# A graph network of two layers: layer norm between the layers feature-major through a centred weight, source table ahead of the destination table

### Which function is being tuned?

```python
x = layernorm(x + relu(sum over relations r of
        segment_sum(x[src] * norm, dst | r) @ W_rel[r]  + h_bias + x @ loop_weight))
# layernorm(x) = (x - mean(x)) / sqrt(var(x) + 1e-5), over the 128 features

x_src, x_dst = x[src], x[dst]
e = (x_dst - x_src) @ theta_w.T + x_src @ phi_w.T
e = relu(batchnorm(e) over the edges); e = relu(batchnorm(e @ fc1_w.T))
x = layernorm(x + relu(x + segment_mean(e, dst)))
```

### Which lines change?

The layer norm between the layers no longer goes node-major first. ACC keeps relu(sums) + x, feature-major, in place: for that x is kept transposed, in XT (the memory of X), which ScalarE writes in the first pass in place of xT. h_bias is added with the loop product. Since subtracting the mean is a linear map, a matrix `center` (the identity, less 1/128 everywhere) stands in for it, and `ctab` holds center, and center times both weight blocks of thph. One product of a window of ACC with `ctab[:, 0:128]` gives the centred rows node-major, one with `ctab[:, 128:256]` the source table but for the scale, one with `ctab[:, 256:384]` the destination table but for the scale.

1. *Source table and X.* For each step u TensorE makes the centred rows and the source table into one of three pairs of PSUM banks, 2 * (u % 3) and the next (`centred`). ScalarE squares the centred rows with a sum along the features (`squares`), VectorE makes variance plus eps, ScalarE the root, VectorE the reciprocal; ScalarE scales the table window by window into bst, VectorE scales the centred rows into X. VectorE's residuals (relu and add) run three steps ahead.
2. *Destination table, behind it.* TensorE multiplies into banks 6 and 7 (`dst_tables`), ScalarE scales into xT (`scaled_a`), VectorE splits from there (`split_a`).
3. *Stores and waits.* SP stores all of btab, then all of atab. GpSimd waits for the stores of btab only; the copies L572 are gone. SP itself waits for atab ahead of the digits.
4. *Start.* x is loaded window by window into xn, between the loads of the edge types; TensorE waits for it at the transpose. ScalarE's wait for x is gone, and a Sqrt of one column stands at the top of its program.
5. The last step of the node stages has 2 windows in place of 4.

```diff
+            act.activation(small[:, 60:61], ones[:, 0:1], ACT.Sqrt)
             act.wait_ge(edges_in["src"], 48)
...
-            act.wait_ge(x_in, 32)
             act.sem_inc(z_copied, 2)
             def copy_z(g, h, use):
-                act.activation(xn[:, h, 0:D], win(X, g), ACT.Copy).then_inc(xwin_ready, 1)
...
-                        act.activation(xT[:, h, 0:D], PS[:, 7, 0:P], ACT.Copy).then_inc(xwT_ready, 1)
+                        act.sem_inc(xw_free, 1)
+                        act.activation(XT[:, bass.ds(g * TNODES, TNODES)], PS[:, 7, 0:P], ACT.Copy).then_inc(xwT_ready, 1)
...
+            def squares(u, s):
+                take(act, cb_ps)
+                for w in windows_of(u):
+                    v = u * WPB + w
+                    ins = act.activation(square[:, u % 3, w, :], PS[:, 2 * (u % 3), w * D:(w + 1) * D], ACT.Square,
+                                         accum_out=ssq[:, bass.ds(v, 1)])
+                ins.then_inc(squares_ready, 1)
+            def src_tables(u, s, use):
+                if not last(u, NBU):
+                    squares(u + 1, 1 - s)
...
+                take(act, var_ready)
+                act.activation(ln_mv[:, at_u, 1], ln_mv[:, at_u, 0], ACT.Sqrt).then_inc(sd_ready, 1)
+                take(act, r_ready)
...
+                for w in range(n):
+                    ins = act.activation(bst[:, s, w * D:(w + 1) * D], PS[:, 2 * (u % 3) + 1, w * D:(w + 1) * D], ACT.Copy, scale=ln_r[:, bass.ds(u * WPB + w, 1)])
...
+            def scaled_a(u, s, use):
+                take(act, a_ps)
+                take(act, as_free)
+                for w in windows_of(u):
+                    ins = act.activation(xT[:, s, w * D:(w + 1) * D], PS[:, 6 + s, w * D:(w + 1) * D], ACT.Copy,
+                                         scale=ln_r[:, bass.ds(u * WPB + w, 1)])
...
+            def centred(u, s, use):
+                take(pe, xres_ready)
+                take(pe, cb_free, 2)
+                for w in windows_of(u):
+                    for half in range(2):
+                        mm = pe.matmul(PS[:, 2 * (u % 3) + half, w * D:(w + 1) * D], ACC[:, bass.ds((u * WPB + w) * TNODES, TNODES)],
+                                       ctab[:, half * D:(half + 1) * D], start=True, stop=True, skip_group_check=True)
+                mm.then_inc(cb_ps, 1)
...
+            def residual0(u):
+                cols = bass.ds(u * (WPB * TNODES), len(windows_of(u)) * TNODES)
+                dve.scalar_tensor_tensor(out=ACC[:, cols], in0=ACC[:, cols], scalar=0.0, in1=XT[:, cols],
+                                         op0=ALU.max, op1=ALU.add).then_inc(xres_ready, 1)
+            def normalise0(u, s, use):
...
+                take(dve, squares_ready)
+                step(dve.tensor_scalar(ln_mv[:, at_u, 0], ssq[:, at_u], 1.0 / D, EPS, ALU.mult, ALU.add))
+                dve.sem_inc(var_ready, 1)
+                if u + 3 < NBU:
+                    residual0(u + 3)
+                take(dve, sd_ready)
+                step(dve.reciprocal(ln_r[:, at_u], ln_mv[:, at_u, 1]))
+                dve.sem_inc(r_ready, 1)
+                for w in range(n):
+                    v = u * WPB + w
+                    ins = dve.tensor_scalar(win(X, v), PS[:, 2 * (u % 3), w * D:(w + 1) * D], ln_r[:, bass.ds(v, 1)], None, ALU.mult)
...
-                take(dve, a_ps)
+                take(dve, as_ready)
...
-                step(dve.tensor_copy(hi, ps))
-                step(dve.tensor_tensor(res, ps, hi, ALU.subtract))
+                step(dve.tensor_copy(hi, a_s))
+                step(dve.tensor_tensor(res, a_s, hi, ALU.subtract))
...
-            pool.wait_ge(tabs_done, 1)
+            pool.wait_ge(bst_out[0], 16 * (NBU - NBU // 2))
+            pool.wait_ge(bst_out[1], 16 * (NBU // 2))
```

More of the change, by code:

```diff
@@ L361, in by_pairs, with windows_of @@
             body(n - 1, 0, n // 2)
+        def windows_of(u):
+            return range(NW - WPB * u + 1 if last(u, NBU) else WPB)
         def first_use(use):
@@ L460, in _ @@
             sp.wait_ge(rows_out, 16 * 6)
[L461 to L470, removed]
@@ L482, in _, with first_pass @@
[L482 to L486, removed]
+            def first_pass(g, h, use):
+                take(sp, xw_free)
+                if last(g, NG):
+                    sp.dma_start(xn[0:LASTN, h, 0:D], x[(NW - 1) * TNODES:N, :]).then_inc(x_in[h], 16)
+                else:
+                    sp.dma_start(xn[:, h, 0:D], x[bass.ds(g * TNODES, TNODES), :]).then_inc(x_in[h], 16)
+                    if h == 0:
+                        take(sp, typ_free)
+                        if last(use + 1, NC):
+                            load_types(NC - 1, [ROW, LEDGE])
+                            sp.sem_inc(typ_in, 2 * 16)
+                        else:
+                            load_types(use + 1, [ROW] * TPC)
@@ new lines, in _, with store_b @@
+            sp.sem_inc(xw_free, 2)
+            first_pass(0, 0, 0)
+            first_pass(1, 1, 0)
+            with sp.Fori(1, NG // 2 - 1) as i:
+                first_pass(2 * i, 0, i)
+                first_pass(2 * i + 1, 1, i)
+            for g in range(NG - 3, NG):
+                first_pass(g, g % 2, g // 2)
+            def store_b(u, s, use):
+                n = len(windows_of(u))
+                take(sp, bst_ready)
+                sp.dma_start(btab[bass.ds(u * (WPB * TNODES), n * TNODES), :].rearrange("(w p) d -> p w d", p=P),
+                             bst[:, s, 0:n * D].rearrange("p (w d) -> p w d", w=n)).then_inc(bst_out[s], 16)
@@ L687, in one @@
                         basis_product(1, False)
-                    take(pe, xwin_ready)
+                    reached(pe, "pe", x_in[h], 16 * (use + 1))
                     take(pe, loop_done)
@@ L898, in _ @@
+            by_pairs(act, NBU, scaled_a)
             act.sem_inc(e_free, CPG)
@@ L954, in _, with copy_sums @@
             by_pairs(act, NG, relu_e2)
-            turned_sums(0.0)
+            def copy_sums(u, s, use):
+                if not first_use(use):
+                    take(act, accw_ps)
+                act.activation(xT[:, s, :], ACC[:, bass.ds(u * (WPB * TNODES), WPB * TNODES)], ACT.Copy).then_inc(accw_ready, 1)
+            by_pairs(act, NBU, copy_sums)
+            take(act, accw_ps, 2)
             take(act, var_ready)
@@ L1240, in split_a @@
+            for u in range(3):
+                residual0(u)
+            for u in range(NBU):
+                normalise0(u, u % 2, u // 2)
             def split_a(u, s, use):
-                if not last(u, NBU):
-                    send_normal(u + 1, 1 - s, use + s)
-                take(dve, a_ps)
+                n = len(windows_of(u))
+                take(dve, as_ready)
                 if not first_use(use):
                     reached(dve, "dve", ast_out[s], 16 * use)
-                ps = PS[:, 4 + s, :].rearrange("p (w d) -> p w d", w=WPB)
```

155 lines of the change are left out of this document (68 added, 87 removed).

### What did one profiled run look like?

One profiled execution on the slowest core, in us unless ns is written; L12 is line 12 of the kernel. 1 busy time (PEld: TensorE's weight loads), 2 busy tenths in 40 slices (PEclk: granted clock), 3 DMA queues, 4 the chain that ended last, 5 costly groups with the idle time before them and its releaser, 6 DMA issues. The chain is left out here.

```text
span 2799.4 us, 48564 instructions
## 1 busy us (share of the span) xinstructions
PE 2137.6 (76%) x11161; PEld 1669.8 (60%) x11162; DVE 1196.3 (43%) x3288; ACT 692.1 (25%) x997; POOL 1868.4 (67%) x2429
## 2 busy tenths in 40 slices
PE   3867677676767655688888888888887997999991
PEld 3766666676766645445555555454543336999980
DVE  4534344444343446444444444444445772111116
ACT  3211111111111122111111111111113555666650
POOL 6777777777777721677777777777771006999970
PEclk7988888888888967555555555555557998999995
DMA  5222222222222203333333333333336773333321
GB/s 141 68 68 67 60 67 68 67 60 68 67 67 60 56 17 98 111 112 124 112 124 112 124 112 123 113 123 115 120 118 212 274 280 112 131 134 134 135 90 46
DMA packets 120508, 300.24 MB, mean 107 GB/s; under 512 B 34397, under 2 KB 71282, under 8 KB 101632
## 3 DMA queue, kind: packets, MB, share of 16 engines
q1 hardware_dynamic: 63216, 145.36, 15.8%
q0 software_dynamic: 50176, 102.86, 14.2%
q10 hardware_dynamic: 7056, 51.38, 4.6%
HBM read 235.97 MB, written 63.51 MB: 107 GB/s over the span
## 5 line engine op out<-in xcount | busy, mean ns | idle before, releaser
L563 POOL DMA_INDIRECT G<-in_x,srcT x784 | 745.3, 951 | 252.6 <-issue 181.6
L581 POOL DMA_INDIRECT G<-btab,srcT x784 | 739.8, 944 | 248.8 <-issue 179.8
L654 PE MATMUL PS<-BIG,G 128*128 128x192 f32 x1568 | 362.4, 385 | 282.6 <-PEq L56 280.6
L739 PE MATMUL PS<-ident,G 128*128 128x128 f32 x1568 | 398.5, 435 | 187.0 <-PEq L56 165.4
L654 PEld LDWEIGHTS PS<-BIG,G 128*128 128x128 f32 x1568 | 303.2, 223 | 316.5 <-issue 315.4
L739 PEld LDWEIGHTS PS<-ident,G 128*128 128x128 f32 x1568 | 346.8, 325 | 203.6 <-issue 203.4
L1278 DVE TENSOR_SCALAR ohT<-PS,node_col 80x512 bf16<-80x512 f32 x196 | 146.4, 747 | 531.2 <-DVEq L56 531.2
L598 POOL TENSOR_SCALAR BIG<-iota_w,BIG 128x80 f32<-128x80 f32 x784 | 360.7, 481 | 18.6 <-POOLq L56 15.4
L859 ACT ACTIVATE BIG<-PS 128x768 f32<-128x768 f32 x196 | 158.8, 810 | 776.0 <-ACTq L56 776.0
L908 ACT ACTIVATE BIG<-PS 128x512 f32<-128x512 f32 x196 | 117.0, 597 | 874.3 <-ACTq L56 874.3
L1101 DVE SCALAR_TENSOR_TENSOR BIG<-PS,dst0T,BIG 128x192 f32<-128x192 f32 x784 | 323.0, 414 | 9.9 <-DVEq L56 3.7
(11 more groups left out here) (169 smaller groups left out, 1768.2 us busy)
## 6 DMA issues: line engine op xcount, KB each, us to landing
BIG<-spill SPq DMA_DIRECT2D x98, 1024.0 KB, 4.7
spill<-BIG ACTq DMA_DIRECT2D x49, 1024.0 KB, 4.5
G<-in_x,srcT POOLq DMA_INDIRECT x784, 2.5
G<-btab,srcT POOLq DMA_INDIRECT x784, 2.5
typ_i<-in_edge_type SPq DMA_DIRECT2D x97, 128.0 KB
BIG<-atab SPq DMA_DIRECT2D x196, 60.0 KB, 1.9
atab<-BIG SPq DMA_DIRECT2D x13, 384.0 KB, 2.6
btab<-bst SPq DMA_DIRECT2D x13, 256.0 KB, 2.3
```

Of the source, the lines that this page charges most:

```text
L563: nc.gpsimd.indirect_dma_start(out=G[:, g % 2, t, :], out_offset=None, in_=x, in_offset=bass.IndirectOffsetOnAxis(ap=srcT[:, TPG * g + t:T ...
L581: nc.gpsimd.indirect_dma_start(out=G[:, g % 2, t, :], out_offset=None, in_=btab[:, :], in_offset=bass.IndirectOffsetOnAxis(ap=srcT[:, TPG ...
L654: mm = pe.matmul(PS[:, 2 * c + q // 2, (q % 2) * ZW:(q % 2 + 1) * ZW], G[:, h, TPC * k + q, :], soh[:, p, TPC * c + q, :, :].rearrange("p ...
L739: pe.matmul(PS[:, 2 + k, q * TILE:(q + 1) * TILE], G[:, h, TPC * k + q, :], ident[:, :], start=(q == 0), stop=False, skip_group_check=True)
```

### What were the times without the change?

| | us |
|---|---|
| median of 3 runs | 2803.44 (2800.98 to 2803.85) |
| the profiled execution | 2801.31 |
| its span, first to last instruction | 2799.4 |
| first pass, first gather to last addition to ACC | 11.8 to 1019.2 |
| between the passes, to the first gather from btab | 1019.2 to 1131.8 |
| second pass, to the end of GpSimd's gathers | 1131.8 to 2110.2 |
| two passes over stored edges, last layer norm | to 2799.4 |

### What did the forecast say?

GpSimd's gathers bound both edge passes, with the layer-norm gap between them on the path. 6.2 us at the start plus 40.4 at the 33rd gather took 2801.3 to 2754.7; 2.1 on top gave 2757 us, range 2740 to 2777.

### Faster or slower?

The edit saved 1.6% of the run time.

Median of eight runs each, on one chip: 2801.87 us before (2800.98 to 2803.85), **2756.81 us after** (2754.49 to 2757.76). The ratio is 0.9837, with an interval of 0.9826 to 0.9847: 45.1 us faster, where 2757 was forecast. The profiled execution took 2758.13 us, its span 2755.9.

The account below looks back on a forecast made before the run.

Parts of the forecast that it names:

- The hole: Second pass: after 32 source-table gathers fill G, GpSimd stalls about 14 us until the lookup frees its first quarter.
- Start: First pass: earlier table load gains 1.28 us, TensorE no longer waiting for x gains 4.9; together 6.2 us.
- The pause at 53 us: First pass: GpSimd's 5.24 us wait with G full goes, less the normal pause of 0.30; 4.9 us gained.
- some 11 us earlier: First pass: TensorE's first product, at 54.99 before, starts that much sooner, once it no longer waits for x.
- The source table: Between the passes: thirteen steps, limit 3.7 us each; first gather 58.4 us behind the last addition, where it was 112.6.
- The limit of 3.75 for TensorE at its lower clock: Source table: at the slow clock TensorE needs 3.75 us a step and a wait, so 3.7 was taken as limit.
- rival 2: Source table: ScalarE is the bound, small operations cost 0.54, steps 4.9 us, all 14 us later: 2771 us; chance 0.10.
- The split: Destination table on VectorE: 3.5 us a step, twelve steps and a short one 44 us, done at +100.7.
- From the last split to the first quarter of G: Destination table's store to digits load 2.8 us, then 4.8, about 2 and 1.7 through the lookup: free at +112.1.
- The hole's end: Second pass: the 33rd gather starts at +112.2 us where it was at 152.6, a gain of 40.4 us.
- Port: Fill of G: gathers beside 24 fast casts lose 0.28 us each, 7 us in all, hidden inside the stall: zero.
- rival 4: Lookup pass: with G full, TensorE's period stays above 5.0 us and the backlog remains; at 5.4, 2835 us; chance 0.02.

Follow-up runs that it names:

- experiment 1: Changed kernel with the dropped wait put back: GpSimd's first gather of the second pass waits for both tables' stores; 2787.11 us.
- experiment 2: Changed kernel with the first source-table gather delayed: by memsets 2764.53 and 2771.83 us; by waiting for the destination table's third or fifth store 2756.93 and 2759.17 us.
- experiment 4: Changed kernel without its early Sqrt: 2758.79 us; kernel before with only the window loads of x: 2797.32 us.

### Why was the prediction right, and where its terms were off?

The mechanism was the forecast's: the source table early, 32 gathers, one hole that ends with the destination table, and the rest unchanged but for 1 to 3 us. The hole was to be about 14 us and was 14.15. The terms are less exact than the total, and that the total came within 0.2 us of 2757 is luck. The forecast was 2754.7, and 2.1 us were put on top since the median of three runs lay that far above the profiled execution. The median of eight lies 0.6 above it (2801.87), which would have given 2755.3. The gain itself was 45.1 us where the sum had 46.6. The terms:

- **Start.** Predicted 6.2, measured 3.6 in this trace. The pause at 53 us is gone, the 4.9 of the sum. TensorE starts at 47.98, four microseconds later than "some 11 us earlier" had it, which is just enough: the gather at 53.45 follows with the normal 0.30. At the first gather 0.8 was gained and not 1.28 (11.02 for 11.79): src's rows landed some 0.5 later than in the trace of before (ScalarE's copy, with no table load ahead of it, starts at 5.66; before, that load started at 5.13). The sum had nothing for the rest: the 784 gathers took 1.7 us longer in all, 1.0 of it the first, which began inside a VectorE operation on dst (2.22 us where it had taken 1.17), and the last addition came 0.4 later behind the last gather. 4.9 + 0.8 - 1.7 - 0.4 = 3.6. How gather and operation fall together differs from run to run: the first gather took 1.17 to 2.17 in the others. In the other traces with the changed start and the early Sqrt the whole gain was 3.6 to 5.2.
- **The source table.** Predicted +58.4, measured +53.3. ScalarE sets the step: its copies of the first step start at 1025.37 and those of the eleventh at 1060.06, ten steps of 3.47, not 3.7; two shorter ones end the table. That is 3.5 of the 5.1 us; the first step's copies ended 1.1 earlier (+11.0 for +12.1), and from the last copy to the gather it took 2.9, not 3.4. The limit of 3.75 for TensorE at its lower clock did not apply: its granted clock was 1.00 from 1025 to 1062. The old stretch's 0.71 said nothing of a loop with other waits. The squares were sized nearly right, 0.26 apart where 0.3 was taken; rival 2 (0.54 each) is out.
- **The split.** Predicted 3.5 a step and 44 in all, measured 3.53 (1067.86 to 1106.69 over eleven steps) and 44.3. The average hides two kinds of step: 3.1 to 3.5, and 3.9 to 4.1 for every second one from the fourth on (1077.67 to 1081.79). The long ones are those in which VectorE's loop over pairs of steps turns: its queue's rows for the turn (L361) lie in each of them, and between the steps stand 1.1 to 1.3 us there, 0.35 to 0.7 in the others. The store of two steps before is not the reason. The one for the cast at 1081.79 was issued 4.2 us ahead of it and had landed at 1080.09, and with no gather beside it (experiment 1) the same steps took 3.9 to 4.1:

```profile
1077.61 0.39 SPq L502 DMA_DIRECT2D atab<-BIG  x1
```

- **From the last split to the first quarter of G.** Predicted 2.8 + 8.5 = 11.3, measured 12.8 (1112.20 to 1125.02). The step that failed is the landing of the window load, taken as "about 2" and then 1.7 to ScalarE. The rows for the whole stretch were there: 1131.11 to 1142.59 is 11.5 before, and 10.5 after. A chain that exists before is to be read end to end, not put together from guesses.
- **The hole's end.** The last split ends at +96.6 for +100.7, 4.1 less; the chain behind it took 1.5 more, and from ScalarE's copy to the gather 0.5 more: +110.1 for +112.2, 2.1 less. The start gave 2.6 less. So the errors cancel, and at the 33rd gather 46.1 us stand against the 46.6 of the sum.
- **Port.** 7 us predicted on the fill: the fill took 41.75 (1068.83 to 1110.58) where 31 intervals of 1.249 make 38.7, so 3.0. The operations that cost it are not the casts alone (last section). No gather of the fill took more than 1.28, 0.34 above its usual 0.94. It is hidden, as said; experiment 2 shows that a delay of 11.4 us is too.
- **Backlog** (rival 4). After the hole ScalarE's copies come 3.97 apart (1125.02, 1128.99), below GpSimd's 5.0, and no gather waits again.
- **After the second pass.** The last gather of the pass started 45.5 us earlier, GpSimd's first row of the last pass over the stored edges 42.6, the end of the span 43.5. Between the second pass and that row GpSimd stands for 215.7 us before, 215.0 with the start alone, and 216.5 to 219.3 in the changed kernel and its eleven variants. So it costs 1 to 3 us and comes with the new layer norm and tables; why is open. The sum had zero for it.

The changed parts by their own worth: start 3.5 us (experiment 4), dropped wait 30.3 with the rest in place (experiment 1), faster layer norm and tables with the wait kept 2801.9 - 2787.1 - 3.5, about 11. The third pair of banks is worth 34 within that order of ScalarE's work; without it the rest of the change gains 10 us.

### What carries over to other kernels?

When a wait on the path is dropped, ask what the freed engine runs into when its buffer is full: here the gain was not the 59 us by which gathers start earlier, but the 42 by which the buffer's first part comes free. A delay on the side with the hole is free up to the hole, a microsecond on the other side counts whole; so the next edits belong to the destination table, and three of them (with the loops written out) gave 13.8 us. The number of buffers in a loop over three engines is to be counted against the order in which the slowest engine takes its steps: one buffer fewer turned a step of 3.5 us into 7.1.

### What did the runs show of the hardware?

- A square with a sum on ScalarE has two rows (0.28 and 0.20) and costs 0.26: the second overlaps the next square.
- A GpSimd memset of 128x4096 holds a VectorE cast for the memset's whole rest (2.65 us for 0.43). An indirect gather's row of 0.94 does not: the three casts that took longest beside gathers took 0.60, 0.60 and 0.50 in the changed kernel, all others there at most 0.43.
- Beside the operations of the split it is mostly the gather that gives way. Of 18 gathers of the changed kernel's fill that start over 0.1 us inside such an operation with over 0.12 of it left, 17 end 0.81 to 0.82 us behind it and one 0.90; one with 0.05 left took its usual 0.94. This holds for the casts and also for the subtractions (both inputs in SBUF), and an operation that starts behind the gather's start does not lengthen it. Not every VectorE operation does this: gathers that started up to 0.5 us inside the second pass's BATCH_NORM_STATS2 or inside its one-hot operations, which read PSUM (0.35 to 0.75 us, experiment 1), took 0.94 to 0.95. GpSimd's and VectorE's rows of the changed kernel:

```profile
1078.74 1.02 POOL L597 DMA_INDIRECT G<-btab,srcT  x1 [0.30 <-issue]
1080.06 1.20 POOL L597 DMA_INDIRECT G<-btab,srcT  x1 [0.30 <-POOLq L56]
1081.57 0.94 POOL L597 DMA_INDIRECT G<-btab,srcT  x1 [0.30 <-issue]
```
```profile
1078.25 0.69 DVE L1301 TENSOR_TENSOR resid<-xT,BIG 128x512 f32<-128x512 f32 x1
1079.18 0.43 DVE L1303 CAST BIG<-resid 128x512 bf16<-128x512 f32 x1 [0.24 <-DVEq L56]
1079.75 0.69 DVE L1304 TENSOR_TENSOR BIG<-resid,BIG 128x512 bf16<-128x512 f32 x1
1081.79 0.43 DVE L1300 CAST BIG<-xT 128x512 bf16<-128x512 f32 x1 [1.34 <-DVEq L56]
```

  The subtractions end at 1078.94 and 1080.44, the gathers beside them 0.82 later, at 1079.76 and 1081.26; the third gather starts ahead of its cast and takes 0.94.
- Products of one shape took 2.02 us a step where TensorE waited 1.3 to 1.8 between them (granted clock 1.00, so 2.4 GHz), and 3.75 where it waited 3.35 (0.50, 1.2 GHz).
